# Two groups of heads in one output tile, a stream for the graph layer, and a new order table

**Profile.** The page is one execution under the profiler, slowest core; times in us unless marked ns, Lnnn a source line. Parts: engine busy times, 40 slices in busy tenths (PEclk is TensorE's granted clock), DMA queues, the critical chain, the costliest instruction groups (busy, mean ns, idle before and its releaser), DMA issues. The chain is left out here.

```text
span 430.8 us, 9425 instructions
## 1 busy us (share of the span) xinstructions
PE 393.5 (91%) x3196; PEld 258.3 (60%) x3196; DVE 304.9 (71%) x846; ACT 276.0 (64%) x596; POOL 175.7 (41%) x226
## 2 busy tenths in 40 slices
PE   5989998999999999999998999788888999999956
PEld 4645564556666667665655565454456776777724
DVE  4867999547743795637768859878887998568540
ACT  2455454764747656576555976586676777887844
POOL 7813232135621478424796314624233433112200
PEclk9999999999999999999999999699999999999986
DMA  5971160000000011200012130003231314300000
GB/s 148 322 117 22 18 66 14 2 2 0 2 1 2 2 48 35 67 1 2 26 40 85 48 97 5 1 2 93 78 107 59 105 50 138 103 27 14 2 12 12
DMA packets 35007, 21.25 MB, mean 49 GB/s; under 512 B 22928, under 2 KB 31504, under 8 KB 34704
## 3 DMA queue, kind: packets, MB, share of 16 engines
q1 hardware_dynamic: 34960, 20.65, 18.2%
HBM read 16.97 MB, written 3.67 MB: 48 GB/s over the span
## 5 line engine op out<-in xcount | busy, mean ns | idle before, releaser
L1005 ACT ACTIVATE pt<-psum 128x512 f32<-128x512 f32 (+1 forms) x192 | 101.8, 561 | 51.8 <-PE psum L1644 17.5
L1213 DVE TENSOR_REDUCE negm<-psum 128x2 f32<-128x512 f32 x128 | 84.4, 684 | 16.3 <-PE psum L1570 10.7
L782 POOL TENSOR_TENSOR pairsum<-pt 128x256 f32<-128x256 f32 x64 | 46.4, 730 | 85.8 <-ACT pt L1005 79.7
L794 POOL COPY big<-mT 32x1024 bf16<-32x1024 bf16 x32 | 33.1, 1036 | 84.9 <-ACT mT L992 82.7
L1618 PE MATMUL psum<-big 128*128 128x256 bf16 (+1 forms) x256 | 44.5, 262 | 3.1 <-ACT pt L1005 2.5
L1639 PE MATMUL psum<-big 64*128 64x256 f32 x256 | 38.8, 394 | 1.3 <-ACT pt L1005 1.0
L1260 DVE TENSOR_TENSOR oT<-psum,rden 128x256 f32<-128x256 f32 x64 | 27.2, 425 | 17.6 <-ACT rden L1025 17.0
L1210 DVE TENSOR_REDUCE negm<-psum 128x3 f32<-128x384 f32 x64 | 34.4, 552 | 7.4 <-PE psum L1557 7.0
L871 POOL TENSOR_SCALAR xb<-xT,mods_all 128x256 f32<-128x256 f32 x24 | 22.1, 925 | 38.4 <-DVE xT L1135 35.0
L1686 PE MATMUL psum<-pt,room 128*64 128x256 f32 x256 | 34.7, 392 | 1.7 <-ACT pt L1005 1.7
L1135 DVE SCALAR_TENSOR_TENSOR xT<-psum,mods_all,xb 128x256 f32<-128x256 f32 x20 | 9.7, 483 | 36.9 <-PE psum L1769 28.0
(11 more groups left out here) (183 smaller groups left out, 867.6 us busy)
## 6 DMA issues: line engine op xcount, KB each, us to landing
big<-scratch SPq DMA_DIRECT2D x96, 96.0 KB
scratch<-room SPq DMA_DIRECT2D x48, 64.0 KB, 2.0
adj_s<-adj SPq DMA_DIRECT2D x16, 110.0 KB, 3.8
w0s<-w SPq DMA_DIRECT2D x1, 1536.0 KB, 7.8
w3s<-w SPq DMA_DIRECT2D x1, 1088.0 KB, 9.4
room<-wqk SPq DMA_DIRECT2D x8, 128.0 KB, 3.4
xT<-x_t SPq DMA_DIRECT2D x4, 128.0 KB, 2.5
w1s<-w SPq DMA_DIRECT2D x1, 512.0 KB, 7.8
```

The costliest lines, as they stand in the source:

```text
L782: nc.gpsimd.tensor_tensor(pairsum[:, u % SUM_RING, :], pt[:, pt_slot(u), 0:T], pt[:, pt_slot(u), T:2 * T], ALU.add).then_inc(pairsum_ready, 1)
L794: nc.gpsimd.tensor_copy(stacks[SHIFT_ROW:128, b % ROOMS, 0, GH * g:GH * (g + 1), :], mT[SHIFT_ROW:128, at % 2, :].unsqueeze(1).broadcast_t ...
L1005: nc.scalar.activation(pt[:, pt_slot(u), 0:width], psum[:, ST_BANK + u % 2, 0:width], ACT.Exp, scale=EXP_SCALE[layer]).then_inc(pt_ready, 1)
L1213: ins = nc.vector.tensor_reduce(negm[:, g, 0:NT, j], bk.rearrange("p (q k) -> p q k", q=NT), AX_X, ALU.max, negate=True)
```

**Starting point.**

| | before |
|---|---|
| median of 3 runs | 433.75 us (432.05 to 433.76) |
| profiled execution: its own time / its span | 432.48 us / 430.8 us |
| PE busy | 393.5 us (91%) |
| PE weight loads (overlap PE) | 258.3 us (60%) |
| DVE busy | 304.9 us (71%) |
| ACT busy | 276.0 us (64%) |
| POOL busy | 175.7 us (41%) |
| mean granted TensorE clock | 0.98 |

**Reference program.**

```python
att = softmax(energy, axis=-1)                     # (B, 16, 256, 256); layer 2 divides by sqrt(128)
out = einsum('bhqk,bhkd->bhqd', att, v)            # d = 8
out = moveaxis(out, 1, 2).reshape(B, N, 128)
out = out @ Wp.T + bp                              # layer 3: out @ Wproj + bproj
```

**Modification.** In layers 2 and 3 eight heads share an output tile of the same 256 columns. Heads 0 to 3 of the eight have their values in columns 0 to 7 of their 32 and ones in columns 16 to 23; heads 4 to 7 have them in columns 8 to 15 and 24 to 31. The other columns are zero, and the second four add to the first four in PSUM. A tile holds 64 rows of outputs, the projection's weights are laid out to match, and each attention has 2 tiles instead of 4. The graph layer (on DVE with the edges) becomes a stream K of its own on each engine, with its own count of updates of x and two further waits. The table is new on all four engines.

```diff
-HEADS_PER_O = {0: 2, 2: 4, 3: 4}
+HEADS_PER_O = {0: 2, 2: 8, 3: 8}
+O_TILES = {0: 2, 2: 4, 3: 4}
+O_SHARES = {layer: HEADS_PER_O[layer] // O_TILES[layer] for layer in O_TILES}
+SUM_ROW = 16
...
-PROJECT_CHUNKS = {0: [(0, 3), (3, 6), (6, 8)], 2: [(0, 2), (2, 3), (3, 4)], 3: [(0, 2), (2, 3), (3, 4)]}
+PROJECT_CHUNKS = {0: [(0, 3), (3, 6), (6, 8)], 2: [(0, 1), (1, 2)], 3: [(0, 1), (1, 2)]}
...
 ORDER = dict(
     PE=(
...
-        "2S 2P 2S L S 2L T 3S 6L T S 3L S 2P 5L S T 2L 2P S 2L T 2P S L 2P S T 2L S T 3L 3S 2L 2P 2L S T 2L 2S 2L 2S 2P "
...
+        "2L 2S L S 2P T S L S 2L S T S 2P 6L S 2P 3L T S 5L S K 2P S 2K T S K 2L 2K S T 2P 3K 3S T S 2P 2K S 2K 2S 2K S "
...
 def x_after(*phase):
-    return X_UPDATES.index(phase) + 1
+    return X_UPDATES_BY_LANE[phase in SIDE].index(phase) + 1
...
-        wpad = {2: sb("wp2s", [128, 4, D]), 3: sb("wproj3s", [128, 4, D])}
+        wpad = {2: sb("wp2s", [128, 2, D]), 3: sb("wproj3s", [128, 2, D])}
...
+        def wait_x(eng, phase):
+
+            eng.wait_ge((x_ready, x1_ready)[phase in SIDE], x_after(*phase))
...
-                nc.gpsimd.memset(vpad[:], 1.0)
+                step(nc.gpsimd.memset(vpad[:], 0.0))
+                by_share = vpad[:].rearrange("x r t (c s j) n -> x (r t c) s j n", s=2, j=4)
+                for share in range(2):
+                    at = SUM_ROW + DH * share
+                    nc.gpsimd.memset(by_share[:, :, share, :, at:at + DH], 1.0)
...
                     nc.scalar.preload_act_table_set(GELU_SET)
+                    if ended_before("layer1", ("mlp", layer, b)):
+                        act.wait_ge(y1_sum, NT * len(ended_before("layer1", ("mlp", layer, b))))
...
-                                nc.vector.stream_shuffle(rden[:, o % 2, :], psum[:, O_BANK + o % 2, 0:T], [DH] * 32
+                                nc.vector.stream_shuffle(rden[:, o % 2, :], psum[:, O_BANK + o % 2, 0:T], 
+                                    [SUM_ROW + DH * (row // DH % 2) for row in range(32)]
...
+                    wait_x(dve, ended_before("mlp", ("layer1", b))[-1])
...
-                            ins = nc.vector.tensor_copy(vpad[:, vroom, t, :, 0:DH], src)
...
+                        for share in range(2):
+                            out = dst[:, :, share, :, DH * share:DH * (share + 1)]
+                            if layer == 2:
+                                ins = nc.vector.tensor_tensor(out, src[:, :, share], by_share(bv2[:, :])[:, :, share], ALU.add)
+                            else:
+                                ins = nc.vector.tensor_copy(out, src[:, :, share])
...
-                            at = m * (h % hpo)
+                            at = m * (h % tiles)
+                            share = h % hpo // tiles
...
-                                                   start=(k == 0), stop=(k == NT - 1))
+                                                   start=(k == 0 and share == 0),
+                                             stop=(k == NT - 1 and share == O_SHARES[layer] - 1))
...
-                                     norm=norm, project=project, mlp=mlp, layer1=layer1, qkv=qkv))))
+                                 L=lane({"late mods": late_mods} | dict(norm=norm, project=project, mlp=mlp, qkv=qkv)),
+                                 K=lane(dict(layer1=layer1))))
```

More of the change, by code:

```diff
@@ L239, with lane @@
 MORE = "more of this tick"
-def lights(phases):
+def lane(phases):
     going = {}
@@ L280 @@
     PE=(
[12 rows of a table removed]
[12 rows of a table added]
     ),
     ACT=(
[9 rows of a table removed]
[8 rows of a table added]
     ),
     DVE=(
[10 rows of a table removed]
[9 rows of a table added]
     ),
     POOL=(
-        "28L 16A 8L 11A 14L A 3L A 9L A 3L A 2L A 20L 6A Z A Z 4A 17L A 11L A 3L A 2L Z A Z A 4Z 21L 6A Z A Z 4A 13L A 8L "
-        "A 5L A L A 3L A M 2L 6Z 9L 2M 9L M 4L M 16L M 21L M 2L 2M 9L M 9L M 12L 2M 9L M 12L 2M 9L 2M 12L 3M 13L 2M 9L M "
-        "4L 2M 8L 4M 8L 2M 12L "
[3 rows of a table added]
     ),
@@ L329 @@
 X_UPDATES = [p for p in ENDED_ORDER if p[0] in ("project", "mlp", "layer1") or p[:2] == ("norm", "2b")]
+X_UPDATES_BY_LANE = [[p for p in X_UPDATES if (p in SIDE) == side] for side in range(2)]
 QKVS = [p for p in LIGHT_ORDER if p[0] == "qkv"]
@@ L336, in x_before, with ended_before @@
     earlier = [p for p in ENDED_ORDER[:ENDED_ORDER.index(phase)] if p in X_UPDATES and p[-1] == phase[-1]]
-    return X_UPDATES.index(earlier[-1]) + 1 if earlier else 0
+    return earlier[-1] if earlier else None
 def x_after(*phase):
-    return X_UPDATES.index(phase) + 1
+    return X_UPDATES_BY_LANE[phase in SIDE].index(phase) + 1
+def ended_before(name, phase):
+    return [p for p in ENDED_ORDER[:ENDED_ORDER.index(phase)] if p[0] == name]
 def h_after(name, b):
@@ L586, in cond_seq_kernel @@
         x_ready = sem("x_ready")
+        x1_ready = sem("x1_ready")
         ff_ready = sem("ff_ready")
@@ L718, in _ @@
                 for src, dst in ((wp2, wpad[2]), (wproj3, wpad[3])):
-                    by_j = src.rearrange("(g j d) n -> j d g n", g=4, j=4)
-                    for j in range(4):
-                        sp.dma_start(dst[32 * j:32 * j + DH, :, :], by_j[j]).then_inc(pads_in, 16)
+                    by_tile = src.rearrange("(c s j d) n -> s j d c n", c=2, s=2, j=4)
+                    for share in range(2):
+                        for j in range(4):
+                            at = 32 * j + DH * share
+                            sp.dma_start(dst[at:at + DH, :, :], by_tile[share, j]).then_inc(pads_in, 16)
                 for a, (_, layer, b) in enumerate(QKVS):
@@ L752, in _ @@
                 for b in range(B):
-                    sp.wait_ge(x_ready, x_after("mlp", 3, b))
+                    wait_x(sp, ("mlp", 3, b))
                     sp.dma_start(out_t[b], xT[:, b, :]).then_inc(out_stored, 16)
@@ L864, in norm @@
                     gb = {"0a": GB0A, "0b": GB0B, "2a": GB2, "2b": SH2, "3a": GB3A, "3b": GB3B}[name]
-                    updates = x_before(("norm", name, b))
-                    if updates:
-                        pool.wait_ge(x_ready, updates)
+                    update = x_before(("norm", name, b))
+                    if update:
+                        wait_x(pool, update)
                     else:
@@ L925, in _ @@
                 merge("POOL", dict(A=pair_sums(), M=spreads(), Z=stack_rooms(),
-                                   L=lights(dict(norm=norm, layer1=layer1, qkv=qkv))))
+                                   L=lane(dict(norm=norm, qkv=qkv)), K=lane(dict(layer1=layer1))))
             @block.scalar
@@ L1096, in _ @@
                 merge("ACT", dict(E=exps(), M=shift_rows(), R=reciprocals(), G=first_values(),
-                                  L=lights(dict(norm=norm, mlp=mlp, layer1=layer1, qkv=qkv))))
+                                  L=lane(dict(norm=norm, mlp=mlp, qkv=qkv)), K=lane(dict(layer1=layer1))))
             @block.vector
@@ L1423, in layer1 @@
                             nc.vector.scalar_tensor_tensor(out=xT[:, b], in0=sfb[:], scalar=0.0, in1=xT[:, b],
-                                                           op0=ALU.max, op1=ALU.add).then_inc(x_ready, 1)
+                                                           op0=ALU.max, op1=ALU.add).then_inc(x1_ready, 1)
                         yield
@@ L1449, in qkv, with by_share @@
                     for t in range(NT):
[L1450 to L1454, removed]
-                            ins = nc.vector.tensor_copy(vpad[:, vroom, t, :, 0:DH], src)
+                        def by_share(values):
+                            return values.rearrange("p (c s j d) -> p c s j d", s=2, j=4, d=DH)
+                        src = by_share(bank(v)[:, t * D:(t + 1) * D])
+                        dst = vpad[:, vroom, t].rearrange("p (c s j) n -> p c s j n", s=2, j=4)
+                        for share in range(2):
+                            out = dst[:, :, share, :, DH * share:DH * (share + 1)]
[3 more added lines that the diff above has]
+                                ins = nc.vector.tensor_copy(out, src[:, :, share])
                         ins.then_inc(vpad_ready, 1)
@@ L1460, in _ @@
                 merge("DVE", dict(X=maxima(), O=outputs(), G=first_values(),
-                                  L=lights({"late mods": late_mods} | dict(
-                                      norm=norm, project=project, mlp=mlp, edges=edges, layer1=layer1, qkv=qkv))))
+                                  L=lane({"late mods": late_mods} | dict(norm=norm, project=project, mlp=mlp, qkv=qkv)),
+                                  K=lane(dict(edges=edges, layer1=layer1))))
             @block.tensor
@@ L1492, in norm @@
                     if x_before(("norm", name, b)):
-                        pe.wait_ge(x_ready, x_before(("norm", name, b)))
+                        wait_x(pe, x_before(("norm", name, b)))
                     else:
@@ L1660, in values @@
                 def values(layer, b, heads):
```

(8 more changed lines are left out.)

**Forecast.** TensorE was taken to bound the kernel, busy 393.5 of 430.8 us. 433.75 less 6.4 for projection matmuls and 4 for idle time given back made about 423 us, range 412 to 434.

**After the run.** The edit saved 2.6% of the run time.

The changed kernel took 422.68 us, the median of 4 runs (421.78 to 424.76), against 433.75 us: ratio 0.9744, 95% interval 0.9710 to 0.9779. The profiled execution took 424.76 us, the longest of the four, with a span of 422.9 us; its trace therefore shows 7.9 us of the 11.1 us (spans 430.8 and 422.9).

The account below looks back on a forecast made before the run.

Parts of the forecast that it names:

- TensorE's 16 projection matmuls: Later two layers: 16 projection matmuls of 400 ns go from TensorE, saving 6.4 us, almost wholly on the path.
- The lighter VectorE and ScalarE, and the free graph layer: Between 240 and 360 us: less VectorE and ScalarE work and a separate graph stream return some 4 of 13.3 us idle.
- The clock's dip: From 240 us: mean clock falls to 0.91, 9% of 35 us or about 3 us; may or may not return, none counted.
- Value copies: On VectorE: 16 half-sized value copies are added, priced by the shuffle at 7.1 us at most.
- The tail keeps its chain: At the kernel's end: the chain of operations stays as it was, with no gain or loss counted.
- The other side: All four redrawn orders: TensorE may wait for the graph layer's exchanges, 13.3 us less 6.4, giving 441 us; slower chance 0.12.

**Why the prediction was right.**

The main cause of the 11.1 us is the new order applied to the packed kernel, not the work taken away by itself. With eight heads to a tile in the old order (packing alone) the kernel took 0.9958 of the time before (interval 0.9915 to 1.0002); the new order, with the graph layer's own stream as a fifth, brought the same packed work to 0.9744: 0.4% and a further 2.1%, or 1.8 and 9.3 us. Packing is the condition for it: with the saved matmuls and the saved vector and scalar operations run a second time in the new order the kernel took 0.9962, and with four heads to a tile put into that order 1.0142. Whether an order drawn afresh for four heads to a tile would gain as well was not tried.

The prediction gave 423 us and 422.68 were measured. Its total was right, its direction too; the split was not. It put 6.4 us on the work that TensorE no longer does and 4 us on the order and the lighter engines; packing alone brought about 1.8 us and the new order a further 9.3. That the sum came out within a microsecond is therefore luck: one term was too large by about what the other lacked.

**TensorE's 16 projection matmuls, 6.4 us, almost wholly on the path.** The size was nearly right, by an error that hardly mattered: 16 times the mean of a record, 400 ns, though each such matmul leaves two overlapping records. The busy time of these projections fell from 18.2 to 11.2 us, 7.0 us, or 0.44 us a matmul. That it lies almost wholly on the path is where the step failed. With packing alone TensorE's busy time fell by 4.4 us, its idle time rose by 1.8, and the span shrank by 2.6: an engine that is busy 91% of the span is not one whose every microsecond counts. Run a second time, the 16 projection matmuls that are left cost 4.6 us in the new order and 2.5 in the old; each figure is uncertain by about 2.7 us, so that the orders differ in this is not shown.

**The lighter VectorE and ScalarE, and the free graph layer, give back a third of the 13.3 us that TensorE idles between 240 and 360 us.** This step failed in place: TensorE idled 14.7 us there after the change. In the old order the relief was not time either: with packing alone ScalarE was busy 11.3 us less and VectorE 9.8, and the kernel gained about 1.8 us. What the new order won shows in these four stretches, first of the packed kernel in the old order and then of the changed kernel (start and end, length, then busy us and count of TensorE, weight loads, VectorE, ScalarE and GpSimd, granted clock, DMA share, GB/s):

```profile
0.00:80.00 80.00, 70.43 (x450) 45.57 (x450) 62.68 (x165) 38.77 (x80) 32.39 (x60) 1.00 0.43 95
80.00:240.00 160.00, 156.79 (x1170) 99.74 (x1170) 102.39 (x253) 99.64 (x208) 84.76 (x107) 0.99 0.07 21
240.00:360.00 120.00, 105.33 (x999) 66.81 (x996) 95.78 (x288) 80.27 (x180) 44.81 (x47) 0.97 0.21 62
360.00:429.00 69.00, 56.58 (x558) 41.40 (x550) 34.20 (x111) 45.99 (x97) 14.18 (x14) 0.92 0.13 40
```

```profile
0.00:80.00 80.00, 71.23 (x469) 45.94 (x469) 64.27 (x166) 39.68 (x83) 33.29 (x61) 1.00 0.44 95
80.00:240.00 160.00, 157.53 (x1186) 101.82 (x1186) 106.95 (x266) 103.14 (x212) 86.34 (x109) 1.00 0.08 23
240.00:360.00 120.00, 105.34 (x992) 68.11 (x988) 95.34 (x286) 80.63 (x179) 44.49 (x47) 0.96 0.23 65
360.00:423.00 63.00, 54.30 (x534) 39.62 (x526) 32.81 (x100) 44.11 (x92) 12.10 (x12) 0.92 0.11 34
```

TensorE's idle time from 240 to 360 us is the same, 14.7 us. Up to 240 us the new order idles 1.5 us less. After 360 us, up to each span's end, it idles 8.6 us instead of 11.6. Together that is most of the 5.3 us between the two spans, and 0.7 us is busy time; the medians differ by more (2.1%, 9.3 us), and where the rest lies these traces do not show.

The largest piece of the 3.0 us after 360 us is one wait of 2.2 us, in whose place the changed kernel has 0.6. These are TensorE's rows (start and length in us, then the operation) from the last value matmuls to the last layer's last projection, again first in the old order and then in the new:

```profile
410.35 0.86 PE L1664 MATMUL psum<-pt,vpad 128*32 128x256 f32 x16
413.39 0.67 PE L1721 MATMUL psum<-oT,wproj3s 128*128 128x256 f32 x2 [2.19 <-DVE oT L1232]
```

```profile
403.51 0.86 PE L1714 MATMUL psum<-pt,vpad 128*32 128x256 f32 x16
404.43 1.99 PE L1798 MATMUL psum<-room,w3s 128*128 128x256 f32 x8
407.06 1.53 PE L1771 MATMUL psum<-oT,wproj3s 128*128 128x256 f32 x4 [0.63 <-DVE xT L1155]
```

In the old order TensorE has no other matmul ahead of the projection while VectorE and ScalarE turn the last tile's sums into its product, and stands 2.19 us (1.4 us in the kernel before). In the new order four matmuls of an MLP, 1.99 us, come between; the tile's steps run in part behind them, and TensorE stands 0.63 us.

VectorE's standing before the residual updates, 36.9 us before, 36.2 with packing alone and 24.0 after, moves with the order as well, but not with the time: with the saved matmuls and the saved vector and scalar operations run a second time it is 24.7 us in a kernel no faster than the one before (0.9962). The Trainium skill, in "DVE: scalar operands, raw-bit mode, write accounting and state across instructions", section "5. Flops that outlive an instruction", says of VectorE's queue that it is one in-order queue. These rows agree as far as they go: VectorE stood idle in front of an update whose input was late, and ran nothing that follows it. That anything that follows was ready is not shown.

**The clock's dip, of which nothing was counted.** Right: it came back, 0.96 and 0.91 in the 80 us from 240 us on, where the kernel before had 0.91 and 1.00.

**Value copies, at most 7.1 us more.** They grew by 1.2 us, from 3.8 to 5.0.

**The tail keeps its chain, of which nothing was counted.** From 360 us to the end TensorE's idle time fell from 10.4 us in the kernel before to 8.6, a gain that the prediction did not have. The kernel before, in the columns of the four stretches:

```profile
360.00:431.00 71.00, 60.40 (x578) 44.02 (x570) 37.41 (x124) 49.94 (x108) 14.18 (x14) 0.93 0.13 40
```

**The other side: an order that makes TensorE wait, 441 us.** The change as made did not do this. The new order with four heads to a tile did: 439.5 us, with TensorE idle for 42.1 us instead of 34.5.

Two things stay open. Which part of the 2.1% is the graph layer's stream's and which the redrawing's was not separated: no run has the new order without that stream. And why the old order loses more by added work than it gains by removed work was measured, not explained: doubling the shuffle, reciprocal and product of the 16 tiles that packing removes cost 9.9 us in the kernel before, removing them with 16 projection matmuls gained about 1.8 us (between nothing and 3.7). The copies stand ahead of the originals and lengthen each tile's chain, which removed work does not shorten for the tiles that stay; whether that is the reason no run shows.

**What to carry to other kernels.**

Where every engine follows a fixed order, treat work taken away and an order drawn for the lighter load as one change: measure the removal alone first (here 0.4%), for most of its worth may come only after the order is redrawn (here 2.1% more). Then look in the trace for the waits that a new order can fill, above all at the end, where the last tile's chain can run behind other matmuls. Doubling an operation tells what adding it costs, not what removing it gains; here the two were 9.9 and about 1.8 us in the same order. To price an operation, count operations and not records, and see whether they stand alone or in a row: the group fell by 0.44 us for each matmul taken away, which its busy time over its 16 matmuls (0.57 us) missed and the mean of a record (0.40 us) met only by accident.

**What the runs showed of the hardware.**

An fp32 matmul of 128x128 by 256 columns appears as two records of about 400 ns that overlap. In the trace of the kernel before, at a granted clock of 1.00, three such matmuls in a row span 1.56 us and one by itself 0.70 us (start and length in us, then the operation and its records):

```profile
252.91 1.56 PE L1742 MATMUL psum<-oT,wp2s 128*128 128x256 f32 x6
256.34 0.70 PE L1742 MATMUL psum<-oT,wp2s 128*128 128x256 f32 x2
```

So each further one in a row adds 0.43 us, and the 0.57 us that a matmul has on average in the two later layers before the change (9.0 and 9.2 us for 16 each) is a mixture of the two. The Trainium skill, in "FP8 and Floating Point Precision", section "TensorE Precision Notes", counts four passes through the array for true fp32. With a column per cycle, as the skill's "TensorE: Matmul & The Clock Gate", section "Step-by-step: what each phase is for", has it, and the full clock of 2.4 GHz, this makes 0.43 us, an estimate from those pages. The trace agrees for a matmul that follows another; for one by itself the measured 0.70 us decides.
